# Batch 0's late chain two tiles earlier, batch 1's turn and projections inside attention, modulation 1 inside layer 0's tile loop

## Chip, cores, metric

One core of a Trainium2 chip runs the whole kernel. The metric is the device time of one execution in microseconds; the time before is the median of three runs.

## What is computed

Two transformer layers over x of shape (2, 512, 256): 2 batches of 512 tokens, width 256. Each layer normalises, applies a modulation (a shift, a scale and a gate per batch, from a 256 x 1536 matrix), runs causal attention with 16 heads of 16, and a mixture of experts (layer 0: 8 experts, top 2, hidden 176, SiLU; layer 1: 16 experts, top 4, hidden 512 before gating, clipped and gated by a sigmoid). Inputs and outputs are float32.

```python
mod = (_silu(L0_c) @ L0_wmod).reshape(2, 6, 1, -1)
h = _layernorm(x) * (1 + ca) + sa
x = x + ga * attention(h)          # causal, 16 heads
h = _layernorm(x) * (1 + cb) + sb
x = x + gb * mixture_0(h)          # top 2 of 8
...                                # layer 1: the same with biases, mixture_1 top 4 of 16
```

## The kernel before

Five engines run five hand-written queues (`@block.sync`, `gpsimd`, `scalar`, `vector`, `tensor`), joined by semaphores only. What stands where in a queue is written by hand in Python, so an instruction can be late for its own wait or for that of the one ahead of it.

**Attention.** A `fill` is one projection (`FILLS`, 12 to a layer): q and k of a batch for eight heads (a *unit*: 0 and 1 are batch 0's, 2 and 3 batch 1's) or the values of two token tiles. A fill needs the batch's normalised rows turned (`turn_batch(l, 0, b)`, transposes on TensorE, moved out by ScalarE in `move_transposed`). ScalarE reads a q or k fill out of its bank twice (`move_fill`), VectorE splits it in three bf16 parts (`split_fill`) and reads layer 1's value fills itself. `spread_unit` then copies the parts into `big` with 6 DMAs a side, 12 to a unit.
The work goes by 8 groups of 4 heads, two to a unit. For each group TensorE computes scores by query in 6 chunks (`scores_by_query`), VectorE takes their maxima (`maxima`, L1131) and splits them (`split_maxima`, L1136 and L1137), TensorE turns them, VectorE copies them to `mT` (`move_maxima`) and SP sends them as two small DMAs into the rows of the unit (`send_maxima`, L498). Period p of the attention loop then computes the scores by key of group p in 10 chunks on the two banks `ps[4]` and `ps[5]` (L1649; ScalarE takes the exponential of each, L830), with the scores by query of group p + 2 between them, and weighs the values of group p - 1. Chunk 0 of a period waits for the rows of maxima of its group, and for a group of a new unit the scores by query wait for all 12 copies.

**Mixture.** The tokens are sorted into tiles of 128 rows of one expert, 15 for each batch in layer 0 (`PART`), 47 in layer 1. Step s of the tile loop turns tile s (`pe_x`, L1835), multiplies tile s - 1 by its first matrix (`pe_h`: a bias matmul L1850, then L1853), turns the hidden rows of s - 2 (`pe_hT`, L1862) and computes the output of s - 3 (`pe_y`, L1874). GpSimd gathers the rows of tile s + 4 when tile s has been turned (L696); SP stores results (L578). Batch 0's tiles come first. In the loop's shadow stands batch 1's gating and, from step 21, *batch 0's late chain*: GpSimd gathers batch 0's results (`gather_result`, L628, before the gathers of tiles 22 and 23), VectorE combines them with x (`combine`, L1016 to L1030), takes statistics, GpSimd takes the root (`inverse_root`, L624), VectorE normalises (L1002), TensorE turns the batch (step 26) and projects (`FILL_STEPS`: steps 27, 28, 30 and 31; the two value fills after the loop).

**Layer 1's modulation** is computed from `wmods[1]`, loaded by SP when the projection of batch 0 is done: `modulation_columns(1)` (L1528) before `places` (L1797, the table of which token stands at which place), and `modulation_rows(1)` (L1539) in step 0. SP keeps the rows in DRAM (`keep_rows`) and broadcasts them to all partitions (`spread_rows`, L521, 1 MB into `modbc`).

## Time and profile before

| | |
|---|---|
| median of 3 runs | 634.12 us (630.45 to 634.54) |
| profiled execution | 631.48 us |
| its span on the core | 629.5 us |
| mean granted TensorE clock | 0.911 |
| TensorE busy | 517.1 us, 82% |
| VectorE busy | 368.1 us, 58% |
| ScalarE busy | 248.2 us, 39% |
| GpSimd busy | 236.7 us, 38% |

The span runs from 0 to 629.5 us: attention 0 to about 147, mixture 0 to 263.4, attention 1 to about 400, mixture 1 to the end. A busy share is a mean over these stages; what an edit is worth is read from the wait that ends last at its place. PE is TensorE, PEld its weight loads, DVE VectorE, ACT ScalarE, POOL GpSimd, and SPq the DMA queue of SyncE.

### The profile page before, as it was taken

What the parts mean: (1) busy time and instruction counts of PE and PEld (TensorE: products, weight loads), DVE (VectorE), ACT (ScalarE), POOL (GpSimd) and SP (SyncE); (2) the same over time, 40 slices, a digit from 0 to 9 for tenths busy, and PEclk for the clock granted to TensorE, in tenths of its full rate; (3) what the DMA queues carried; (4) which work ended last, traced back from release to release, by engine and by line L of the source; (5) the groups of instructions that cost most, each with busy time, mean ns of one, the idle gap of its engine ahead of it and who ended that gap; (6) DMA issues with size and microseconds to landing.
All of it is one profiled execution on the core that took longest, in us unless ns stands there. A gap on an engine that the chain in (4) does not pass through costs nothing.

```text
span 629.5 us, 9922 instructions
## 1 busy us (share of the span) xinstructions
PE 517.1 (82%) x3222; PEld 344.8 (55%) x3222; DVE 368.1 (58%) x857; ACT 248.2 (39%) x546; POOL 236.7 (38%) x240
## 2 busy tenths in 40 slices
PE   4987879997899958953979898745699999999970
PEld 3454546556588847632546455545366666666640
DVE  4559766644565445655767864489954445445433
ACT  1425536660233313300546565414244444444330
POOL 2223220010343461242403600140458777777650
PEclk9999979997799989965989999955699999999995
DMA  8887260058142441785525803640334454454446
GB/s 295 102 104 102 36 135 3 12 234 277 34 143 94 123 129 60 104 153 120 69 33 78 294 2 138 248 197 28 105 71 82 80 84 74 77 84 75 69 48 209
DMA packets 36658, 69.30 MB, mean 110 GB/s; under 512 B 7172, under 2 KB 29140, under 8 KB 35720
## 3 DMA queue, kind: packets, MB, share of 16 engines
q0 software_dynamic: 14832, 32.00, 28.2%
q1 hardware_dynamic: 21496, 36.69, 19.2%
q8 instruction: 28, 0.46, 0.3%
q14 instruction: 14, 0.11, 0.1%
q10 hardware_dynamic: 288, 0.05, 0.0%
HBM read 39.84 MB, written 16.01 MB: 89 GB/s over the span
## 4 chain that ended last, share of the span: by engine, by line
PE 63%; DMA 14%; DVE 11%; issue 5%; ACT 3%; POOL 3%; SPq 1%; POOLq 0%; ACTq 0%; DVEq 0%
PE bank L1853 16%; PE bank L1874 9%; PE bank L1679 5%; PE bank L1649 5%; DMA big<-mT 4%; PE bank L1629 4%; PE bank L1571 3%; PE bank L1593 3%; DVE mx L1131 3%; PE bank L1835 2%; PE bank L1797 2%; PE bank L1862 2%; PE bank L1850 2%; POOL ptm L628 2%; PE bank L1632 2%
## 5 line engine op out<-in xcount | busy, mean ns | idle before, releaser
L1131 DVE TENSOR_REDUCE mx<-bank 128x4 f32<-128x512 f32 (+2 forms) x96 | 98.0, 1041 | 42.3 <-PE bank L1632 41.7
L830 ACT ACTIVATE ptm<-bank 128x512 f32<-128x512 f32 x160 | 92.9, 597 | 59.6 <-PE bank L1652 56.8
L1853 PE MATMUL bank<-big,ptm 128*128 x308 | 115.9, 499 | 0.0
L696 POOL DMA_INDIRECT ptm<-token_rows,token x77 | 76.4, 992 | 88.9 <-DVE token L1359 44.1
L706 POOL DMA_INDIRECT sums<-ptm,token x47 | 74.2, 1580 | 30.9 <-ACT ptm L909 28.3
L463 POOL DMA_DIRECT2D big<-parts x72 | 39.0, 548 | 109.3 <-PE bank L1652 40.4
L1874 PE MATMUL bank<-big,ptm 128*128 (+1 forms) x308 | 79.9, 381 | 0.0
L1649 PE MATMUL bank<-big 98*128 98x128 bf16 (+3 forms) x256 | 67.3, 307 | 15.3 <-DMA big<-mT 10.9
L1629 PE MATMUL bank<-big 96*128 96x128 bf16 (+3 forms) x256 | 64.7, 320 | 12.2 <-DMA big<-parts 6.8
L1853 PEld LDWEIGHTS bank<-big,ptm 128*128 128x128 f32 x308 | 55.3, 196 | 26.2 <-issue 23.5
L1453 DVE TENSOR_SCALAR tok<-bank 128x256 f32<-128x256 f32 x47 | 20.0, 425 | 75.2 <-PE bank L1853 73.2
L1874 PEld LDWEIGHTS bank<-big,ptm 128*128 128x128 f32 (+1 forms) x308 | 52.8, 191 | 5.7 <-issue 0.3
L892 ACT ACTIVATE ctxden<-tok 128x256 f32<-128x256 f32 x47 | 19.6, 417 | 87.1 <-DVE tok L1453 87.1
L1632 PE MATMUL bank<-constb 128*128 128x128 bf16 x256 | 52.9, 233 | 0.0
L1649 PEld LDWEIGHTS bank<-big 98*128 98x128 bf16 x256 | 25.3, 99 | 46.3 <-ACT ptm L830 17.6
L624 POOL TENSOR_TENSOR rstd<-vareps,neghalf 128x4 f32<-128x4 f32 x8 | 8.5, 1065 | 106.7 <-DVE vareps L994 106.7
L1652 PE MATMUL bank<-constb 128*128 128x128 bf16 x256 | 48.5, 222 | 0.0
L1629 PEld LDWEIGHTS bank<-big 96*128 96x128 bf16 x256 | 26.6, 104 | 28.9 <-issue 20.2
L1835 PE MATMUL bank<-consts,ptm 128*128 128x128 f32 x154 | 31.1, 285 | 13.4 <-DMA ptm<-token_rows,token 11.5
L1679 PE MATMUL bank<-ptm,big 128*32 128x128 f32 (+3 forms) x512 | 41.4, 442 | 0.7 <-issue 0.7
L1862 PEld LDWEIGHTS bank<-consts,ptm 128*128 128x128 f32 (+1 forms) x154 | 20.6, 134 | 26.7 <-issue 24.4
L1835 PEld LDWEIGHTS bank<-consts,ptm 128*128 128x128 f32 x154 | 21.4, 146 | 25.0 <-issue 10.7
(180 smaller groups left out, 851.7 us busy)
## 6 DMA issues: line engine op xcount, KB each, us to landing
big<-parts POOLq DMA_DIRECT2D x72, 128.0 KB, 6.0
big<-in_moe_dram SPq DMA_DIRECT2D x1, 6144.0 KB, 19.3
big<-in_moe_dram POOLq DMA_DIRECT2D x1, 4096.0 KB, 13.2
results<-ptm SPq DMA_DIRECT2D x30, 128.0 KB, 1.7
big<-in_moe_dram SPq DMA_DIRECT2D x1, 3456.0 KB, 12.0
big<-parts SPq DMA_DIRECT2D x24, 128.0 KB, 5.7
modbc<-modulation_rows SPq DMA_DIRECT2D x2, 1024.0 KB, 4.6
big<-in_moe_dram SPq DMA_DIRECT2D x1, 2048.0 KB, 7.8
```

The lines of the kernel that those rows point to most:

```text
L696: nc.gpsimd.indirect_dma_start(out=xt[:, i % 4, :], out_offset=None, in_=(halves[i // PART] if l == 0 else tokens_dram)[:, :], in_offset=b ...
L706: nc.gpsimd.indirect_dma_start(out=acc[i % 2][:, :], out_offset=bass.IndirectOffsetOnAxis(ap=token[:, i:i + 1], axis=0), in_=yt[:, i % 4, ...
L830: nc.scalar.activation(dst, src, ACT.Exp).then_inc(b_exp[l], 1)
L1131: nc.vector.tensor_reduce(mx[:, g % 2, :].rearrange("p (j i) -> p j i", j=HG)[:, j0:j0 + n, i], a_view(c), AX.X, ALU.max).then_inc(a_max[l ...
L1629: nc.tensor.matmul(dst[:, j, :], qr[u][0:SROWS, hl, i * P:(i + 1) * P], kr[u][0:SROWS, hl, 0:w], start=True, stop=False)
L1632: last = nc.tensor.matmul(dst[:, j, w - P:w], ident_b, causal_b, start=False, stop=True)
L1649: nc.tensor.matmul(ps[4 + c % 2][:, col:col + S - k * P], kr[u][0:MROWS, hl, k * P:(k + 1) * P], qr[u][0:MROWS, hl, k * P:S], start=True, ...
L1652: last = nc.tensor.matmul(ps[4 + c % 2][:, col:col + P], causal_b, ident_b, start=False, stop=True)
L1679: last = nc.tensor.matmul(ps[6][32 * j:32 * j + 32, k * P:S], vaug[:, b * TB + k, hg * HG + j, :], pt[:, g % 2, j, PK[k]:PK[k] + S - k * P ...
L1835: last = nc.tensor.transpose(stage_bank(l, 0, off)[:, k * P:(k + 1) * P], xt[:, r, k * P:(k + 1) * P], ident)
L1853: last = nc.tensor.matmul(dst, xtT[:, off % 2, k, :], moe_w1(l, k, e), start=False, stop=(k == KD - 1))
L1874: last = nc.tensor.matmul(dst, hidT[0:HK[l], off % 2, k, :], moe_w2(l, k, e), start=False, stop=(k == 1))
```

## The change

- **Modulation 1**: its columns go from ahead of batch 0's places to behind step 19 of the tile loop (`PART + 4`), its rows from step 0 to behind step 21; ScalarE's and VectorE's parts go with them. Its rows stand in `ctxden` instead of `parts`. The broadcast into `modbc` is issued by ScalarE at the head of period 2 of attention 1 instead of by SP ahead of the rows of maxima.
- **Batch 0's late chain**: turn at step 23 instead of 26, fills at steps 24, 24, 26 and 27 instead of 27, 28, 30 and 31; SP sends unit 0's q side behind the store of tile 21 instead of 26. The second `combine` moves from step 23 to 22, `normalise` from 25 to 23.
- **Hidden rows of layer 0** are copied out by ScalarE (`act_hT`) instead of VectorE.
- **Batch 1 in layer 1**: the turn goes from ahead of group 1's third chunk of scores into period 0 behind chunk 5 (`LATE_TURN`), the fills 6 to 11 behind chunks 6 to 9 of period 0 and 0 and 1 of period 1 (`LATE_FILLS`), in the two banks of the scores by key. VectorE takes the maxima of group 1 before it combines batch 1's results.
- **Queues**: SP sends both sides of unit 1, GpSimd none. GpSimd's first gather of layer 0 waits for the zeroing of the two halves alone; the other zeroing is waited for before layer 1's loop.
- Batch 1's slots, places and gate weights come one step earlier on VectorE.

Core of the diff:

```diff
@@ modulation 1
-        columns_bank = [ps[7], ps[2]]
+        columns_bank = [ps[7], ps[3]]
...
@@ tables of the order
-        FILL_STEPS = [12, 13, 15, 16]
+        FILL_STEPS = [9, 9, 11, 12]
...
-        TURN1 = [2, 6]
-        def fill_bank(n):
-            return ps[n] if n < 4 else ps[4 + n % 2]
+        TURN1 = 2
+        LATE_FILLS = {(0, 6): 6, (0, 7): 7, (0, 8): 8, (0, 9): 9, (1, 0): 10, (1, 1): 11}
+        LATE_TURN = (0, 5)
+        def fill_bank(l, n):
+            return ps[n] if n < 4 else ps[4 + (n + (l == 1 and n >= EARLY)) % 2]
...
@@ SP
-                spread_unit(sp, nc.sync, l, 1, (0,), spread[1])
-                if l == 1:
-                    sp.wait_ge(x_new[0], NT // 2)
-                    spread_rows(1)
+                spread_unit(sp, nc.sync, l, 1, (0, 1), spread[1])
...
-                        if i == 8:
+                        if i == SLOTS_T[0] - 9:
+                            spread_unit(sp, nc.sync, 1, 0, (0,), spread[0])
                             keep_rows(1)
-                        if i == SLOTS_T[0] - 4:
-                            spread_unit(sp, nc.sync, 1, 0, (0,), spread[0])
@@ GpSimd
-                spread_unit(pool, nc.gpsimd, l, 1, (1,), spread_by_pool[1])
...
-                pool.wait_ge(zeroed, 16 * (B + 3))
                 if l == 0:
                     pool.wait_ge(pv_ps[0], NG)
-                    pool.wait_ge(first_stored, 16)
+                    pool.wait_ge(first_stored, 16 * (B + 1))
@@ ScalarE
                 for p in range(NG):
+                    if (l, p) == (1, 2):
+                        act.wait_ge(x_new[0], NT // 2)
+                        spread_rows(act, nc.scalar, 1)
                     for c in range(NB):
...
                         exponent(p, c)
+                        if l == 1 and (p, c) == LATE_TURN:
+                            move_transposed(1, 0, [1])
+                        if l == 1 and (p, c) in LATE_FILLS:
+                            move_fill(1, LATE_FILLS[p, c])
...
-                    if l == 1 and (not known or 0 <= off - 2 < n):
+                    if not known or 0 <= off - 2 < n:
                         act_hT(ii, off - 2)
@@ VectorE, layer 1's attention
                     split_maxima(0)
+                    maxima(1, 0)
+                    move_maxima(0)
+                    maxima(1, 1)
+                    maxima(1, 2)
+                for c in range(3, NA):
+                    maxima(1, c)
+                split_maxima(1)
+                if l == 1:
                     combine(0, 2)
-                    move_maxima(0)
                     combine(0, 3)
                     statistics(1, 0, 1)
-                    maxima(1, 0)
-                    maxima(1, 1)
-                    normalise(1, 0, 1, measured=True)
-                    split_fill(1, 6)
...
@@ VectorE, layer 0's tile loop
                         if s == PART + 6:
                             combine(0, 0)
-                        if s == PART + 8:
+                        if s == PART + 7:
+                            modulation_columns(1)
                             combine(0, 1)
                             statistics(1, 0, 0)
-                        if s == PART + 10:
+                        if s == PART + 8:
                             normalise(1, 0, 0, measured=True)
...
+                        if s == PART + 11:
+                            modulation_rows(1)
@@ TensorE, attention
+                        if l == 1 and (p - (c == 0), (c - 1) % NB) in LATE_FILLS:
+                            wait_fill_read(pe, 1, LATE_FILLS[p - (c == 0), (c - 1) % NB])
                         scores_by_key(p, c)
...
+                        if l == 1 and (p, c) == LATE_TURN:
+                            pe.wait_ge(mT_ready[1], 2)
+                            turn_batch(1, 0, 1, xhat_ready[1], TB)
+                        if l == 1 and (p, c) in LATE_FILLS:
+                            pe.wait_ge(b_exp[1], NB * p + c)
+                            fill(1, LATE_FILLS[p, c])
@@ TensorE, layer 0's tile loop
-                    if s == 0:
-                        pe.wait_ge(wo_read[0], NT // 2)
-                        modulation_rows(1)
...
+                    if s == PART + 4:
+                        modulation_columns(1)
+                    if s == PART + 6:
+                        modulation_rows(1)
+                    if s == PART + 8:
+                        pe.wait_ge(rows_read, 4)
                         turn_batch(1, 0, 0, xhat_ready[1], TB)
-                    if s == PART + 12:
+                    if s == PART + 9:
                         pe.wait_ge(ld_wqkv[1], 16)
```

The order of the instructions at three places follows. A row gives the line, the operation, output and inputs, the shape, the semaphores it waits for and a count; the lines of the kernel after are a few lower or higher than before.

TensorE at the end of layer 0's attention, before: the context's turn (L1691), the columns of modulation 1 (L1528), then batch 0's places (L1797).

```order
L1691 MATMUL bank<-consts,ctxden 128x128 [waits ctx_ready0,mT_ready0,ctxden_ready0]
L1691 MATMUL bank<-consts,ctxden 128x128 x3
L1528 MATMUL bank<-silc,big 128x2 [waits silu_done,ld_mod1]
L1528 MATMUL bank<-silc,big 128x2 x7
L1797 MATMUL bank<-parts,ptm 128x16 [waits place_of]
L1797 MATMUL bank<-parts,ptm 128x16
```

After:

```order
L1692 MATMUL bank<-consts,ctxden 128x128 [waits ctx_ready0,mT_ready0,ctxden_ready0]
L1692 MATMUL bank<-consts,ctxden 128x128 x3
L1797 MATMUL bank<-parts,ptm 128x16 [waits place_of]
L1797 MATMUL bank<-parts,ptm 128x16
L1797 MATMUL bank<-parts,ptm 128x16 [waits place_of]
```

The columns have left the row between the turn and the places; nothing stands there in their stead.

TensorE in layer 1's attention, before: batch 1's turn (L1556) and the first value fill (L1587) between group 1's scores by query (L1629, L1632), with the fill in bank 2 and the scores in banks 0 and 1.

```order
L1629 MATMUL bank1<-big 128x256
L1632 MATMUL bank1<-constb 128x128
L1556 MATMUL bank4<-consts,tok 128x128 [waits feat_ready1,xhat_ready1,mT_ready1]
L1556 MATMUL bank4<-consts,tok 128x128 x3
L1556 MATMUL bank5<-consts,tok 128x128 [waits feat_ready1]
L1556 MATMUL bank5<-consts,tok 128x128 x3
L1587 MATMUL bank2<-wqkv,feat 128x256 [waits feat_ready1,v_ready1]
L1587 MATMUL bank2<-wqkv,feat 128x256 x3
L1629 MATMUL bank0<-big 128x384 [waits a_max1,spread_by_pool0,spread0]
L1632 MATMUL bank0<-constb 128x128
```

After, behind chunk 6 of period 0 (L1630 and L1633 scores by query, L1650 and L1653 scores by key, L1588 value fills):

```order
L1630 MATMUL bank0<-big 128x512
L1633 MATMUL bank0<-constb 128x128
L1588 MATMUL bank3<-wqkv,feat 128x256 [waits feat_ready1,v_ready1,b_exp1]
L1588 MATMUL bank3<-wqkv,feat 128x256 x3
L1650 MATMUL bank3<-big 128x512 [waits b_exp1,v_ready1]
L1653 MATMUL bank3<-constb 128x128
L1588 MATMUL bank2<-wqkv,feat 128x256 [waits feat_ready1,v_ready1,b_exp1]
L1588 MATMUL bank2<-wqkv,feat 128x256 x3
L1650 MATMUL bank2<-big 128x384 [waits b_exp1,v_ready1]
L1653 MATMUL bank2<-constb 128x128
L1650 MATMUL bank2<-big 128x128
L1653 MATMUL bank2<-constb 128x128
```

The fills stand between scores by key in the same two banks (2 and 3 here are `ps[4]` and `ps[5]`), and each of those scores now waits for `v_ready1` or, behind later fills, `qkf_ready1`: for the reading of the fill ahead of it. The turn stands behind chunk 5, a few rows further up.

VectorE in layer 1's attention, before: group 0's maxima and their split, then the combining of batch 1's results (L1016 on).

```order
L1131 TENSOR_REDUCE mx<-bank 128x2 [waits a_ps1] x4
L1136 TENSOR_SCALAR mneg<-mx 128x16 [waits a_max1]
L1137 SCALAR_TENSOR_TENSOR mneg<-mx,mneg 128x16 [waits dve_own]
L1016 TENSOR_SCALAR ptm<-ptm,gate 128x256 [waits acc_loaded2]
L1016 TENSOR_SCALAR ptm<-ptm,gate 128x256
L1019 SCALAR_TENSOR_TENSOR ptm<-ptm,gate 128x256 [waits dve_own]
L1019 SCALAR_TENSOR_TENSOR ptm<-ptm,gate 128x256
L1028 TENSOR_TENSOR ptm<-ptm,modbc 128x512 [waits dve_own]
L1030 TENSOR_TENSOR x<-x,ptm 128x512 [waits dve_own]
L1144 COPY mT<-bank 32x128 [waits m_tr1,x_new0]
```

After (L1135 maxima, L1140 and L1141 split, L1148 the copy to `mT`, L1020 the first instruction of combining):

```order
L1135 TENSOR_REDUCE mx<-bank 128x2 [waits a_ps1] x4
L1140 TENSOR_SCALAR mneg<-mx 128x16 [waits a_max1]
L1141 SCALAR_TENSOR_TENSOR mneg<-mx,mneg 128x16 [waits dve_own]
L1135 TENSOR_REDUCE mx<-bank 128x4 [waits a_ps1]
L1148 COPY mT<-bank 32x128 [waits m_tr1]
L1135 TENSOR_REDUCE mx<-bank 128x4 [waits a_ps1]
L1135 TENSOR_REDUCE mx<-bank 128x2 [waits a_ps1] x4
L1140 TENSOR_SCALAR mneg<-mx 128x16 [waits a_max1]
L1141 SCALAR_TENSOR_TENSOR mneg<-mx,mneg 128x16 [waits dve_own]
L1020 TENSOR_SCALAR ptm<-ptm,gate 128x256 [waits acc_loaded2]
L1020 TENSOR_SCALAR ptm<-ptm,gate 128x256
```

Group 1's six maxima and their split now stand between group 0's split and the combining, and the copy to `mT` goes ahead of the combining too. The normalising of batch 1 (L1006) follows behind two maxima of group 2.

## Rows read from the trace of the kernel before

**Rows 1.** the chain of waits, 136 to 240 us (start us, us, what)

```profile
142.41 7.92 DMA big<-in_wmod_dram
...
150.37 3.57 PE bank L1528 x16
...
167.27 3.61 PE bank L1539 x8
...
211.00 0.87 PE bank L1874 x4
...
213.13 0.88 PE bank L1874 x4
```

**Rows 2.** VectorE's timeline, 136 to 200 us (start, us, engine, line, op, out<-in, count)

```profile
149.34 1.22 DVE L1328 TENSOR_TENSOR ptm<-place,consts 128x1024 f32<-128x1024 f32 x1
...
169.19 0.42 DVE L1433 COPY ptm<-bank 128x256 f32<-128x256 f32 x1
```

**Rows 3.** TensorE's timeline, 140 to 350 us; in brackets the idle time before and its releaser

```profile
171.07 0.24 PE L1850 MATMUL bank<-ptm,ones_b 96*128 x1
...
224.95 0.44 PE L1835 MATMUL bank<-consts,ptm 128*128 128x128 f32 x2 [2.45 <-DMA ptm<-token_rows,token]
...
231.65 0.69 PE L1835 MATMUL bank<-consts,ptm 128*128 128x128 f32 x2 [3.81 <-DMA ptm<-token_rows,token]
...
263.40 3.62 PE L1587 MATMUL bank<-wqkv,feat 128*128 128x256 f32 x16
271.21 0.22 PE L1629 MATMUL bank<-big 96*128 96x128 bf16 x1 [4.20 <-DMA big<-parts]
...
292.71 1.94 PE L1556 MATMUL bank<-consts,tok 128*128 128x128 f32 x8 [10.19 <-issue]
...
333.27 0.38 PE L1649 MATMUL bank<-big 98*128 98x512 bf16 x1
```

**Rows 4.** stretches: busy PE, PEld, DVE, ACT, POOL; granted clock; DMA share; GB/s

```profile
230.00:232.00 2.00, 0.35 (x2) 0.29 (x2) 0.00 (x0) 0.00 (x0) 1.69 (x2) 0.62 0.51 149
...
236.00:238.00 2.00, 2.00 (x12) 1.76 (x11) 1.90 (x4) 0.54 (x2) 0.00 (x0) 0.67 0.17 60
```

**Rows 5.** GpSimd's timeline, 214 to 340 us

```profile
227.24 1.15 POOL L628 DMA_INDIRECT ptm<-results,slot_u  x1 [0.30 <-issue]
...
255.82 1.69 POOL L463 DMA_DIRECT2D big<-parts  x3 [12.28 <-ACT parts L798]
...
333.68 3.67 POOL L463 DMA_DIRECT2D big<-parts  x7 [21.55 <-PE bank L1652]
```

**Rows 6.** VectorE's timeline, 280 to 300 us

```profile
281.40 0.61 DVE L1016 TENSOR_SCALAR ptm<-ptm,gate 128x256 f32<-128x256 f32 x2 [1.54 <-DMA ptm<-results,slot_u]
...
289.40 0.17 DVE L994 TENSOR_SCALAR vareps<-mv 128x4 f32<-128x4 f32 x1
...
291.21 1.39 DVE L1002 TENSOR_SCALAR tok<-x,mv,rstd 128x256 f32<-128x256 f32 x4
299.26 0.76 DVE L1041 TENSOR_TENSOR big<-bank,rows 128x256 f32<-128x256 f32 x2 [6.65 <-PE bank L1587]
```

**Rows 7.** ScalarE's timeline, 303 to 305 us

```profile
303.63 0.69 ACT L797 ACTIVATE tok<-bank,qkb 128x512 f32<-128x512 f32 x1 [8.11 <-PE bank L1593]
304.22 0.68 ACT L798 ACTIVATE parts<-bank,qkb 128x512 bf16<-128x512 f32 x1
```

**Rows 8.** the chain of waits, 300 to 360 us

```profile
314.23 7.99 DMA big<-mT
...
336.69 7.15 DMA big<-mT
...
355.51 2.28 DVE mneg L1137
```

**Rows 9.** DMA issues, of the whole span and of 357 to 360 us

```profile
modbc<-modulation_rows SPq DMA_DIRECT2D x2, 1024.0 KB, 4.6
...
big<-mT SPq DMA_DIRECT2D x2, 4.0 KB, 2.9
```

136 lines of the change are left out of this document (58 added, 78 removed).

## The prediction

> **What bounds the kernel now.** I read the chain that ended last first, from the end of layer 0's attention (136 us) to layer 1's third attention period (335), since every edit lies there; then TensorE's own timeline for idle gaps, the granted clock by stretch, and the timelines of the engines that those gaps wait for. All times below are on the clock of the execution before.
>
> The reader is to see a kernel bound by TensorE where its queue runs smoothly (an expert tile of layer 0 every 2.13 us [rows 1]), and by four kinds of hole between: at the end of attention 0 the weights of modulation 1 land (142.41 + 7.92) and 3.57 us of columns come before batch 0's places; then come 3.61 us of modulation rows inside step 0 [rows 1]. In the tile loop TensorE waits 2.45 and 3.81 us for tokens that stand behind eight result gathers on GpSimd [rows 3, 5]. After the loop it waits 4.20 us for unit 0's copies and 10.19 us for batch 1's turn [rows 3]. In attention it waits for rows of maxima that land 7.99 and 7.15 us after they are sent [rows 8]. The hole of 3.81 us is followed by a stretch at 1.2 GHz (a granted clock of 0.50): the clock falls in 230 to 232 and is back in 236 to 238, some 5 us later [rows 4].
>
> **A. Start of layer 0's mixture.** The columns leave the queue in front of the places. Their gain is not the 7.92 us of the DMA: the places need the marks of VectorE, whose last instruction ends at 149.34 + 1.22 = 150.56 [rows 2]. So the places start at 150.6 instead of 153.9, 3.3 earlier, and projection and residual follow by as much (the idle time ahead of them stays, so I leave the low clock there as it is). The modulation rows behind tile 0 also go. What is late next is VectorE: its statistics stand before tile 0's copy, which starts at 169.19 [rows 2], 3.3 earlier now, so that it ends at 166.3. The first bias matmul follows at 166.5 against 171.07 [rows 3]: **-4.6**. GpSimd no longer waits for the zeroing of the sums before its first gather; TensorE is in the projection until 163, so that is worth nothing by itself. VectorE's slots one step earlier save half a us of a wait that the two table loads of ScalarE mostly fill anyway: **-0.5**. The transposes of hidden rows go from VectorE to ScalarE, some 0.42 us per 2.13 us step; ScalarE then does about 1.1 us per step and hides it.
>
> **B. Tiles 19 to 29, with the turn three steps earlier.** The columns now run behind step 19 (16 small matmuls; about 1.7 us at full clock, the 3.57 being at half) and the rows behind step 21 (3.5). These 5.2 us fall where TensorE waited for tile 22 and 23: tile 22 no longer waits, and tile 23 still comes at 231.65, since its gather stands behind the last result gather (227.24 + 1.15) [rows 3, 5], with an idle time of 1.9 instead of 3.81. Then batch 0's late chain is bare: the last results land about 2 us after that gather, as tile 23's rows did, at 230.4. Batch 1's two combines, a copy and its statistics took from 281.40 to 289.57, of which I give 3.0 to each combine and 2.0 to the statistics; the root was over by 291.21, I take 1.3, and normalising 1.4 [rows 6]. So the turn can start at 238.1, while step 23 ends at 233.8: 4.3 us of idle time, and by the rows on the clock some 5 us at half behind it, 2.4 us. Turn 0.9, six steps of 2.13, four projections of 1.8 and the three short steps (4.0) give 263.0 + 2.4 = 265.4 for the end of the loop, against 263.4 [rows 3]: **+2.0**. Bounds: -0.7 if the clock holds; +5 if the low clock lasts 4 us longer, and the stores of results that now queue behind the rows of modulation 1 on SP hold up tile 26 for 1 us.
>
> **C. Unit 0's copies.** Two of the four projections run three steps earlier, the last ones four. SP issues its copies behind tile 21's store rather than tile 26's. Before, they are sent from 255.82 on [rows 5] and the scores that need them begin at 271.21 [rows 3], 15.4 us later at most; sent from 248 they are there by 263.5, before the loop ends. TensorE follows the loop with the two value projections (3.62). The 4.20 us of wait go [rows 3], and with them the half clock during group 0's scores, where VectorE's six maxima and split, which ended at 279.86 (281.40 less its 1.54 of idle time [rows 6]), 8.7 after the start, can run in 7.4: **-5.5**. GpSimd gives six copies of unit 1 to SP. Their issue (12 x 0.64 = 7.7 us) stays under the transfer, so this is 0, with -1 to +1.5 in layer 0.
>
> **D. Batch 1 inside the attention periods.** Group 0's maxima are split at 276.4 by B and C (279.86 before). Then on VectorE: group 1's maxima and split 6.9, to 283.3; two combines and statistics 8.0, to 291.3; two maxima of group 2 and a copy 2.1; four normalising steps 1.39 [rows 6]: 294.8. TensorE stands still for over 4 us in period 0 meanwhile, so its turn and its first projection run at half clock: 1.8 + 0.8 of ScalarE's move, to 297.4. From there each projection is a closed loop, since it shares two banks with the scores by key: projection (3.62 / 2 = 1.8 each [rows 3], one at half 3.5), read, next scores. A read by VectorE is 0.76 [rows 6], by ScalarE 1.27 (303.63 to 304.90 [rows 7]). Six projections 12.5, two reads of 0.8 and four of 1.3 give 6.8, five scores between 2.5: 319.2. The eight chunks left of period 1 take 7.7 and end at 326.9 (period 2 took from 333.27 to 336.69 + 7.15 = 343.8 with 1 us of waiting in it, so 9.6 for ten chunks with the weighing among them [rows 3, 8]). VectorE's two splittings among group 3's maxima cost 0.5. Period 2 began at 333.27 [rows 3]. Of the 6.4 gained, 3.5 are B and C's: **-2.9 + 0.5**. Bounds: -3 more if the clock is full throughout; the other end is the third rival.
>
> **E. Periods 2 and 3.** Modbc's 1 MB broadcast moves from a quiet place on SP to ScalarE at the head of period 2 (4.6 us to landing [rows 9]), just when GpSimd starts unit 3's copies, all twelve now instead of the nine it had ready (from 333.68 [rows 5]). The rows of maxima of group 3 are sent then. Such a small DMA took 7.99 and 7.15 us under these copies [rows 8]. Bounds: 2.9 us, as for the row sent in 357 to 360 [rows 9], so no stall (-1, what period 3 waited before); or until all is drained: nine copies took from 333.68 to 343.8, 1.13 each, so twelve 13.6 and the broadcast some 3.5 more, 344 where period 3 could start at 336.6 (+7). I take 340, between, plus 1 of clock, minus the 1 of before: +3.4. GpSimd's products with modbc, beside which VectorE's split took 2.28 us of waiting and work [rows 8], now fall partly into that stall: -1.4. **+2**.
>
> **Sum.** -5.1 + 2.0 - 5.5 - 2.9 + 0.5 + 2 = -9.0. The profiled execution took 631.48 us (span 629.5 and 2.0 around it), so 622.5; it lies 2.6 under the median of the three (634.12) and within their spread (630.45 to 634.54), from which the sum would give 625.1. I say 623.5, between the two. About 1% (6.3 us) is what a measurement of this kernel can tell from no change.
>
> **Rivals.**
> 1. *The rows of maxima are not held up.* For it: the row of 2.9 us, which was sent while 4 MB of weights streamed [rows 9]. Against: both rows under the small copies [rows 8]. E becomes -1 and -1.4 stays partly: 619.5. The Trainium skill would have it so ("DMA: Bandwidth & Descriptors", Queues, rings and completion order): an engine takes packets from its rings in turn, so a small DMA on SP's ring should not wait for GpSimd's backlog. Of the two rows of this trace neither agrees.
> 2. *They wait for the drain.* For it: at 343.8 the row landed when nine copies at the rate of unit 0's (15.4 / 12) were about over. Period 3 starts at 344.2, as before, and all of D is given back there; what stays is the start, less time at half clock: 626.5.
> 3. *The clock stays at half through the interleaved projections* (the other side). Place: periods 0 and 1; between projections TensorE idles 0.8 to 1.3 us in every 3 to 4. Price: five more projections 1.75 each = 8.7, and the scores and weighing of both periods, some 8 us more: 17 in all, 639.5. It decides from 12 us on. Against it: behind tile 23 the clock came back while TensorE still had short gaps in every step [rows 4].
> 4. *Moving batch 0's chain earlier brings nothing*: the turn waits for the results anyway, and TensorE loses more at step 23 than the copies save. Price: another 2 us of wait and 2 of clock: 627. Against it: the copies' 4.20 us vanish whichever step pays.
>
> **Chances.** Forecast 0.50, rival 1 0.15, rival 2 0.20, rival 3 0.05, rival 4 0.10. Faster by over 1% (under 627.8): nearly all of the forecast and rival 1, two thirds of rivals 2 and 4: 0.80. Within 1%: 0.15. Slower: 0.05. The range 615.5 to 631 takes in B, D and E at their ends singly, and leaves out rival 3 and the joint extremes.
>
> **What would show each step.** A: the first bias matmul of layer 0 near 166.5, places directly behind the context's turn. B: an idle gap of about 4 us before batch 0's turn, at granted clock 0.50 behind it; none of over 2 us at tiles 22 and 23. C: no wait for big<-parts after the loop. D: no 10 us gap; projections 3 to 4 us apart in periods 0 and 1; period 2 starting near 321 to 322 on the new clock. E: a wait of 3 to 4 us for the rows of maxima before period 3. The forecast is wrong if the loop ends later than on the old clock by more than 5, if unit 2's copies are not there when period 2 begins, or if mixture 1 (unchanged) changes its length.

## The result and the profile after

The kernel after takes 643.97 us (median of 4 runs, 640.85 to 645.23) against 634.33 beside it: a ratio of 1.0141, 95% interval 1.0084 to 1.0198. It is slower; 623.5 was forecast. Its profiled execution took 640.85 us (span 638.9, granted clock 0.91), 9.37 more than the one before. The ratios use executions in the chip's usual state only, while the medians of the table further down also hold the few that ran in its slower one, one of nine for m1 and two of twelve for s1 (640.88 and 633.95 us without them).

Three rows of the kernel before are needed that did not stand above, all of TensorE's timeline: the turn of group 0's maxima, chunk 0 of period 4 and the first tile of mixture 1.

```profile
280.00 0.27 PE L1667 MATMUL bank<-constb,mneg 128*32 128x128 bf16 x1 [1.86 <-DVE mneg L1137]
...
353.61 0.38 PE L1649 MATMUL bank<-big 98*128 98x512 bf16 x1
...
448.12 0.66 PE L1835 MATMUL bank<-consts,ptm 128*128 128x128 f32 x2 [4.70 <-DMA ptm<-token_rows,token]
```

TensorE's timeline of the kernel after. L1848 is the bias of a tile's first matmul, L1833 tile 23, L1557 a turn, L1869 the bias of a tile's output, L1588 the value projections, L1668 the turn of group 0's maxima, L1650 chunk 0 of a period's scores by key. They answer to [rows 3].

```profile
168.00 0.25 PE L1848 MATMUL bank<-ptm,ones_b 96*128 x1 [0.53 <-issue]
...
230.49 0.44 PE L1833 MATMUL bank<-consts,ptm 128*128 128x128 f32 x2 [1.14 <-DMA ptm<-token_rows,token]
...
237.18 1.94 PE L1557 MATMUL bank<-consts,tok 128*128 128x128 f32 x8 [3.35 <-DVE tok L1006]
...
262.88 0.28 PE L1869 MATMUL bank<-ptm,ones_b 96*128 x1 [1.68 <-ACT ptm L913]
...
269.48 4.47 PE L1588 MATMUL bank<-wqkv,feat 128*128 128x256 f32 x16
...
281.15 0.22 PE L1668 MATMUL bank<-constb,mneg 128*32 128x128 bf16 x1 [2.08 <-DVE mneg L1141]
...
291.26 0.61 PE L1650 MATMUL bank<-big 98*128 98x512 bf16 x1 [2.77 <-DMA big<-mT]
...
301.73 1.91 PE L1557 MATMUL bank<-consts,tok 128*128 128x128 f32 x8
...
335.00 0.38 PE L1650 MATMUL bank<-big 98*128 98x512 bf16 x1
...
349.37 0.39 PE L1650 MATMUL bank<-big 98*128 98x512 bf16 x1 [4.57 <-DMA big<-mT]
...
363.56 0.61 PE L1650 MATMUL bank<-big 98*128 98x512 bf16 x1 [3.08 <-DMA big<-mT]
...
457.49 0.66 PE L1833 MATMUL bank<-consts,ptm 128*128 128x128 f32 x2 [4.79 <-DMA ptm<-token_rows,token]
```

Six pieces between milestones, before and after, add up to the whole difference:

| piece | before | after | difference | forecast |
|---|---|---|---|---|
| to the first bias matmul | 171.07 | 168.00 | -3.1 | -5.1 |
| on to the value projections | 92.33 | 101.48 | +9.2 | +2.0 |
| on to the turn of group 0's maxima | 16.60 | 11.67 | -4.9 | -5.5 |
| on to period 2 | 53.27 | 53.85 | +0.6 | -2.4 |
| on to period 4 | 20.34 | 28.56 | +8.2 | +2 |
| on to mixture 1 | 94.51 | 93.93 | -0.6 | 0 |

(Before, the milestones stand at 171.07, 263.40, 280.00, 333.27, 353.61 and 448.12.) Mixture 1 itself is unchanged, 181.4 us in both. So the loss sits in the tile loop and in periods 2 and 3. The chain of waits after shows what is waited for in both (start, us, what; L986 is VectorE's last step of modulation 1's rows, L525 SP's `keep_rows`):

```profile
252.47 0.29 DVE ctxden L986
...
252.78 0.25 SPq L525
...
253.08 9.18 DMA results<-ptm
...
338.43 10.89 DMA big<-mT
...
354.11 9.41 DMA big<-mT
```

Modulation 1's rows end on VectorE, SP may then go on in its queue, and a store of results issued at once takes 9.18 us to land. Until it has, ScalarE has no buffer for tile 26's output, and TensorE stands still 1.68 us at 262.88. Further down two sends of maxima rows, group 3's and group 4's, take 10.89 and 9.41 us, where [rows 8] had 7.99 and 7.15 for those of groups 1 and 3. TensorE's stretches show what hangs on the first wait (columns as in [rows 4], the clock behind POOL):

```profile
186.00:190.00 4.00, 4.00 (x18) 3.27 (x17) 1.69 (x8) 1.74 (x4) 1.14 (x2) 0.59 0.13 35
262.00:264.00 2.00, 1.12 (x5) 0.77 (x5) 0.00 (x0) 0.86 (x3) 0.00 (x0) 1.00 0.21 73
266.00:268.00 2.00, 1.43 (x5) 0.69 (x4) 0.00 (x0) 0.38 (x1) 0.00 (x0) 0.50 0.00 0
268.00:270.00 2.00, 2.00 (x6) 1.55 (x6) 0.00 (x0) 0.28 (x1) 0.00 (x0) 0.50 0.19 66
301.00:303.00 2.00, 2.00 (x10) 1.63 (x9) 1.97 (x3) 0.89 (x3) 0.00 (x0) 0.50 0.00 0
312.00:314.00 2.00, 1.95 (x6) 0.64 (x4) 0.19 (x1) 0.27 (x2) 0.00 (x0) 1.00 0.00 0
```

The clock is full at 262 and at half from 266 to 270: the value projections take 4.47 us instead of 3.62. It also fell at 186 to 190, behind a wait of 1.04 us that the kernel before hasn't. GpSimd's timeline after, for [rows 5]:

```profile
216.26 0.94 POOL L625 DMA_INDIRECT ptm<-results,slot_u  x1 [3.65 <-DMA results<-ptm]
...
226.48 0.95 POOL L625 DMA_INDIRECT ptm<-results,slot_u  x1 [0.30 <-issue]
...
335.41 6.27 POOL L464 DMA_DIRECT2D big<-parts  x12 [12.73 <-PE bank L1653]
```

The results of batch 0 are still gathered in one block; the last gather is sent at 226.48 (before 227.24), though tile 0 is 3.1 us earlier. Unit 3's copies are now twelve in one go. VectorE's timeline, for [rows 6]:

```profile
280.83 0.18 DVE L1141 SCALAR_TENSOR_TENSOR mneg<-mx,mneg 128x16 bf16<-128x16 f32 x1
...
290.10 0.61 DVE L1020 TENSOR_SCALAR ptm<-ptm,gate 128x256 f32<-128x256 f32 x2
...
299.93 1.36 DVE L1006 TENSOR_SCALAR tok<-x,mv,rstd 128x256 f32<-128x256 f32 x4
```

From the split of group 0's maxima it is 9.1 us to the combining and 18.9 to the normalising (I had 6.9 and 17.0). The DMA issues of 328 to 372 us after, for [rows 9]:

```profile
big<-parts POOLq DMA_DIRECT2D x12, 128.0 KB, 9.7
modbc<-modulation_rows ACTq DMA_DIRECT2D x1, 1024.0 KB, 7.3
big<-mT SPq DMA_DIRECT2D x8, 4.0 KB, 5.2
```

A 128 KB copy took a median of 9.7 us to land and the broadcast 7.3, against 4.6 in [rows 9].

What did the two late sends share the DMA engines with? GpSimd issues the 4 MB of weights for mixture 1 right behind unit 3's copies, at 341.68. The view of DMA queues gives packets, MB and share of the engines; q0 is GpSimd's queue, q1 SP's. After, 358 to 361 us:

```profile
q0 software_dynamic: 41, 1.34, 104.4%
q1 hardware_dynamic: 41, 0.01, 1.2%
```

Before, 357 to 360 us, then 360 to 361 us:

```profile
q0 software_dynamic: 48, 1.57, 121.8%
...
q1 hardware_dynamic: 64, 0.01, 5.4%
```

After, the packets of group 4's rows go one for one with packets of 33 KB, and those are the weights: from 352 us on hardly anything else moves on GpSimd's queue (3.74 MB in 128 packets to 362). So group 4's send, with its 9.41 us, stood beside the weights and not beside the copies. And the send of 2.9 us of [rows 9], group 5's, was issued at 358.5, when the last weights were moving: its 64 packets all went in the microsecond behind them. It does not show that weights let rows pass. Group 4's own send of before (347.21) went out 1.0 us ahead of the weights (348.20) and landed in 4.0 us; after, it went out 12 us behind them.

### The profile page after: what moved, and what is told of

The parts are those of the page before. It is cut to its first block, busy times and chain, and to the rows that moved or that the text cites. A ratio compares the mean times of both kernels' runs of the same rounds, so it can differ in the third digit from the quotient of the medians.

```text
span 638.9 us, 9919 instructions
## 1 busy us (share of the span) xinstructions
PE 524.4 (82%) x3222; PEld 348.0 (54%) x3222; DVE 355.2 (56%) x827; ACT 257.6 (40%) x576; POOL 230.5 (36%) x228
## 4 chain that ended last, share of the span: by engine, by line
PE 42%; DVE 11%; DMA 6%; ACT 2%; issue 1%; SPq 0%; POOL 0%; POOLq 0%; DVEq 0%; ACTq 0%
PE bank L1851 12%; PE bank L1872 7%; DMA big<-mT 3%; PE bank L1650 3%; PE bank L1630 3%; PE bank L1680 2%; PE bank L1594 2%; PE bank L1797 2%; PE bank L1860 2%; PE bank L1833 2%; PE bank L1848 2%; DMA results<-ptm 1%; DVE mx L1135 1%; DMA sums<-ptm,token 1%; PE bank L1588 1%
## 5 line engine op out<-in xcount | busy, mean ns | idle before, releaser
L1135 DVE TENSOR_REDUCE mx<-bank 128x4 f32<-128x512 f32 (+2 forms) x96 | 98.0, 1041 | 43.6 <-PE bank L1633 43.1
L1650 PE MATMUL bank<-big 98*128 98x128 bf16 (+3 forms) x256 | 69.5, 315 | 26.2 <-DMA big<-mT 15.0
L1872 PE MATMUL bank<-big,ptm 128*128 (+1 forms) x308 | 81.9, 389 | 0.0
L1630 PE MATMUL bank<-big 96*128 96x128 bf16 (+3 forms) x256 | 67.3, 329 | 12.5 <-DVE mx L1135 8.9
L464 POOL DMA_DIRECT2D big<-parts x60 | 32.5, 549 | 90.4 <-PE bank L1653 31.3
L1650 PEld LDWEIGHTS bank<-big 98*128 98x128 bf16 x256 | 25.9, 101 | 60.9 <-ACT ptm L826 17.8
L1633 PE MATMUL bank<-constb 128*128 128x128 bf16 x256 | 54.5, 239 | 0.0
L1653 PE MATMUL bank<-constb 128*128 128x128 bf16 x256 | 49.6, 226 | 0.0
L1630 PEld LDWEIGHTS bank<-big 96*128 96x128 bf16 x256 | 27.6, 108 | 29.7 <-issue 21.5
L1833 PE MATMUL bank<-consts,ptm 128*128 128x128 f32 x154 | 31.1, 285 | 10.9 <-DMA ptm<-token_rows,token 6.5
L1442 DVE COPY ptm<-bank 128x256 f32<-128x256 f32 x30 | 12.7, 423 | 40.8 <-PE bank L1833 37.6
```

Of the source, the lines that this page charges most:

```text
L1135: nc.vector.tensor_reduce(mx[:, g % 2, :].rearrange("p (j i) -> p j i", j=HG)[:, j0:j0 + n, i], a_view(c), AX.X, ALU.max).then_inc(a_max[l ...
L1630: nc.tensor.matmul(dst[:, j, :], qr[u][0:SROWS, hl, i * P:(i + 1) * P], kr[u][0:SROWS, hl, 0:w], start=True, stop=False)
L1633: last = nc.tensor.matmul(dst[:, j, w - P:w], ident_b, causal_b, start=False, stop=True)
L1650: nc.tensor.matmul(ps[4 + c % 2][:, col:col + S - k * P], kr[u][0:MROWS, hl, k * P:(k + 1) * P], qr[u][0:MROWS, hl, k * P:S], start=True, ...
L1653: last = nc.tensor.matmul(ps[4 + c % 2][:, col:col + P], causal_b, ident_b, start=False, stop=True)
L1833: last = nc.tensor.transpose(stage_bank(l, 0, off)[:, k * P:(k + 1) * P], xt[:, r, k * P:(k + 1) * P], ident)
```

## The experiments

Eighteen kernels, each held against the kernel before on its own chip, with five rounds. "Ratio" is that comparison; 0.001 is 0.63 us. Medians of different rows can be from different chips, so pairs are compared by ratio. n2, q2 and r3 have the broadcast on ScalarE behind chunk 5 of period 0, as m1 has it; s2 has it on SP, as the kernel before.

| run | edit | median us | ratio (95%) |
|---|---|---|---|
| m1 | after, broadcast early | 641.36 | 1.0070 (1.0035 to 1.0105) |
| m2 | after, SP's loop order of before | 638.18 | 1.0048 (1.0024 to 1.0072) |
| m3 | after, batch 1's order undone | 649.63 | 1.0206 (1.0159 to 1.0253) |
| m4 | m2, chain undone | 637.43 | 1.0026 (0.9997 to 1.0054) |
| n1 | before, modulation 1 moved | 631.72 | 0.9971 (0.9936 to 1.0006) |
| n2 | before, batch 1's order | 651.83 | 1.0275 (1.0238 to 1.0311) |
| n3 | m1 and m2 | 635.17 | 1.0018 (0.9987 to 1.0050) |
| n4 | n3, chain undone | 635.07 | 1.0015 (0.9986 to 1.0043) |
| q1 | m4, batch 1's order undone, broadcast on SP | 638.03 | 1.0049 (1.0021 to 1.0077) |
| q2 | n2, unit 1 by SP | 638.27 | 1.0055 (1.0025 to 1.0086) |
| q3 | n3, unit 3 sent later | 636.51 | 1.0024 (1.0002 to 1.0047) |
| q4 | n1, chain one step earlier | 630.77 | 0.9930 (0.9905 to 0.9956) |
| r1 | q1, unit 1's k side on GpSimd | 630.10 | 0.9884 (0.9836 to 0.9931) |
| r2 | n3, unit 1's k side on GpSimd | 634.73 | 0.9960 (0.9925 to 0.9995) |
| r3 | q4, batch 1's order, queues mended | 631.46 | 0.9938 (0.9898 to 0.9978) |
| r4 | after, rows kept behind all stores | 636.90 | 1.0007 (0.9974 to 1.0039) |
| s1 | after, all queues mended | 635.24 | 0.9969 (0.9934 to 1.0005) |
| s2 | s1 without batch 1's order, broadcast on SP, unit 1's k side behind the root | 629.43 | 0.9885 (0.9849 to 0.9921) |

**SP's queue in the tile loop (m2, r4).**

```diff
@@ m2
-                        if i == SLOTS_T[0] - 9:
+                        if i == SLOTS_T[0] - 4:
                             spread_unit(sp, nc.sync, 1, 0, (0,), spread[0])
-                            keep_rows(1)
+                    keep_rows(1)
```

> The kernel after, with SP's order of before in the tile loop: unit 0's q copies behind the store of tile 26 instead of tile 21, and the rows of modulation 1 kept behind all stores. Theory P (the last tiles are late because their stores stand behind the copies and the rows on SP; ScalarE waits 2.66 us for one, TensorE 1.68, 0.57 and 0.20, and the clock falls to half behind it, which costs 2.01 instead of 1.03 twice and 4.47 instead of 3.62): the value projections start at 264.5 to 265.5 instead of 269.48, and the time is 4 to 5 us less, 639. Rival Q (the q copies are then late and bring a wait ahead of group 0's scores back, some 2 us of the 4.20 of before): 641 to 642. Rival N (group 0's scores wait for copies as long as they gained): no change, 643.5.

The second run, later, moved `keep_rows(1)` alone and left the q copies behind tile 21.

> The kernel after, with one move: SP keeps the rows of modulation 1 behind all stores instead of behind the q copies at the store of tile 21. The q copies stay there. Both mends together gave 5.8 us. Theory JJ (the stores of tiles 22 to 25 wait on SP for VectorE's rows of step 26, issued at 252.78, and then land late since unit 0's copies are under way): 2 to 4 us of it, 640 to 642. Rival KK (it is the transfer of the q copies alone that makes the stores late, whenever they are issued): no change, 643.5.

m2 came out as theory P had it (638.18). Moving the rows alone takes the ratio from 1.0141 to 1.0007 (8.5 us by ratio, 7.1 by medians), at least as much as both together (1.0048) and more than theory JJ allowed. TensorE's timeline of r4 at the loop's end:

```profile
263.58 0.28 PE L1869 MATMUL bank<-ptm,ones_b 96*128 x1 [0.57 <-ACT ptm L913]
...
264.68 3.62 PE L1588 MATMUL bank<-wqkv,feat 128*128 128x256 f32 x16
268.13 0.22 PE L1630 MATMUL bank<-big 96*128 96x128 bf16 x1
```

From the first bias matmul (166.90) to the value projections it is 97.8 us instead of 101.5; these are at full clock, and the scores of group 0 follow without a gap: the 4.20 us of [rows 3] are gone. The store of tile 22 still stands behind the six q copies and takes 8.3 us to land, but it is issued at 248.91 instead of 253.08, and ScalarE no longer waits for it. So it was the wait on SP, not the copies: rival KK falls. Between the two profiled executions 3.7 us lie in the loop and 0.8 behind it, up to the turn of group 0's maxima; 5.9 more lie in the rest of attention 1, and what ties those to the edit is open (r4's profiled execution is the fastest of its twelve).

**The broadcast (m1) and both (n3).**

```diff
                 for p in range(NG):
-                    if (l, p) == (1, 2):
-                        act.wait_ge(x_new[0], NT // 2)
-                        spread_rows(act, nc.scalar, 1)
                     for c in range(NB):
                         exponent(p, c)
+                        if (l, p, c) == (1, 0, 5):
+                            act.wait_ge(x_new[0], NT // 2)
+                            spread_rows(act, nc.scalar, 1)
```

> The kernel after, with one move: ScalarE issues the 1 MB broadcast into modbc behind chunk 5 of period 0 of attention 1 instead of at the head of period 2. Theory S (the loss of the change in periods 2 and 3 is the broadcast's: it is in the queues together with unit 3's twelve copies and holds up the rows of maxima of groups 3 and 4, waits of 4.57 and 3.08 us in the trace after): both waits go mostly, period 4 starts some 6 us earlier against period 2, and the time is about 637. Rival R (the twelve small copies alone hold the rows up, as in the kernel before): the waits shrink by the broadcast's own share at most, 1 to 3 us, 641 to 643. Rival W (the broadcast only gives the wait to something else, such as GpSimd's products): no change, 643.

> The kernel after with both mends of its sends at once: SP's order of before in the tile loop, and the broadcast behind chunk 5 of period 0. Alone they gave 5.8 and 2.6 us. Theory S (two separate losses, and the wait at period 3 or 4 in the trace of the first mend, 4.17 us, goes with the broadcast): the two add up, 634 to 636, with no wait over 2.5 us for the rows of maxima in periods 3 and 4. Rival T (the twelve copies hold the rows up whatever else is sent, once period 2 comes earlier): about 637.5.

m1 gave 2.6 us by medians, which is rival R's range, and 4.5 by ratio, between R and theory S; its interval overlaps that of the kernel after, so the times alone do not settle it. The sends of rows in its chain of waits:

```profile
340.38 7.95 DMA big<-mT
...
351.57 9.20 DMA big<-mT
```

The first is 2.9 us shorter than after, the second hardly. So the broadcast has a part in the wait of period 3, and not in that of period 4: in m1 too, group 4's send stands beside the weights (3.28 MB in 100 packets from 352 to 360). The mends of m1 and m2 add up in n3 by medians (8.8 us for 2.6 and 5.8), not quite by ratio (7.8 for 4.5 and 5.9).

**Unit 3 later (q3).** GpSimd waits for `m_rows[1][1]` at 64 (group 3's rows landed) before unit 3's copies.

> The kernel after with both mends of the sends (635.2), and besides GpSimd's twelve copies of unit 3 wait until the rows of maxima of group 3 have landed. Theory Z (small transfers sent behind a burst of copies wait for the burst, 1.99 us of wait at period 3; the copies have a whole period of slack before group 6's scores need them): the wait at period 3 goes, 633 to 634, unless the rows of group 4 now meet the copies instead, as Rival AA has it: no change, 635, with 3 to 4 us of wait at period 4.

Rival AA held: the wait at period 3 went, and came back larger at period 4, since copies and weights now went out together ahead of group 4's rows. In TensorE's timeline:

```profile
360.79 0.61 PE L1651 MATMUL bank<-big 98*128 98x512 bf16 x1 [7.25 <-DMA big<-mT]
```

**Batch 0's late chain (m4, n4, q4).** The edit restores `FILL_STEPS = [12, 13, 15, 16]`, the turn at `PART + 11`, `combine(0, 1)` at `PART + 8` and `normalise` at `PART + 10`; q4 has all of it one step earlier, on n1.

> The kernel after with batch 0's late chain at its places of before (turn at step 26, projections at steps 27, 28, 30 and 31, combine and normalise as before) and SP's order of before, modulation 1 still behind steps 19 and 21. To be held against the kernel with SP's order alone mended, which differs only by the chain. Theory C (the earlier chain costs a wait of 3.35 us at step 23 and 2.7 us of half clock, and saves the wait of 4.20 for unit 0's copies with its half clock): within 2 us of that kernel, 638 to 641. Rival D (the earlier chain is a plain loss, since its turn waits for results and the copies' wait would be hidden anyway): 3 us or more faster than that kernel, 635 to 636. Rival E (the chain gains as predicted): 3 us or more slower than it, 642 to 644.

> As the kernel with both mends of the sends, and batch 0's late chain at its places of before. Theory C (the chain's move is worth nothing either way, as in the pair with SP's order mended alone: 637.4 against 638.2): within 1 us of the kernel with both mends. Rival D: 3 us or more faster than it; rival E: 3 us or more slower.

> The kernel before with modulation 1 moved (631.7 alone) and batch 0's late chain one step earlier instead of three: turn at step 25, projections at steps 26, 27, 28 and 30, SP's copies of unit 0 behind the store of tile 25. In the trace with modulation 1 alone the scores of group 0 wait 4.24 us for unit 0's copies. Theory BB (one step earlier does not yet make the turn wait for batch 0's results, and takes about 2 us off that wait): 629.5 to 630.5. Rival CC (the stores of the last tiles fall behind the copies on SP and give it back): 631 to 633.

m4 against m2 is 1.0026 to 1.0048, n4 against n3 1.0015 to 1.0018, and s2 against r1 (below) 0.9885 to 0.9884: no pair shows a worth for three steps earlier. One step earlier (q4, 0.9930 against 0.9971) is at most a small gain, since the intervals overlap. The wait for unit 0's copies does go with the earlier projections rather than with SP's place: m2, with the q copies late again, waits 0.91 us for them, m4 with the old chain 3.97.

**Modulation 1 alone (n1)**, on the kernel before, rows kept behind all stores, broadcast as before:

```diff
-                    modulation_columns(1)
                     places(batch_tiles[0], table_room(0))
...
+                    if s == PART + 4:
+                        modulation_columns(1)
+                    if s == PART + 6:
+                        modulation_rows(1)
```

> The kernel before with modulation 1 alone moved: columns behind step 19 and rows behind step 21 of the tile loop, rows kept by SP behind all stores, the broadcast from SP as before. Theory A (the first bias matmul comes 3 to 4 us earlier, and the 5.2 us of columns and rows fall into the waits for tiles 22 and 23, so the loop ends 3 to 4 us earlier): 631.5 to 632.5. Rival H (tiles 22 and 23 wait for gathers of results that wait for stores and not for TensorE, so what was gained at the start is given back there, and the waits were no free room): no change, 634.5 to 636. Rival I (the rows' handling on ScalarE and VectorE in the late loop delays the turn of batch 0): 637.

The median is 2.3 us lower, the interval just reaches 1: theory A by the trace (mixture 1 starts 4.6 us earlier than before), not settled by the times alone.

**Batch 1's order (m3, n2, q2).** m3 undoes it on the kernel after, n2 and q2 make it on the kernel before.

> The kernel after with batch 1's turn and projections and VectorE's order in attention 1 as before (turn and six projections ahead of group 1's third chunk of scores, combining ahead of group 1's maxima); everything else as after. Theory L (batch 1 inside the periods gained only about 1 us against the old order, since turn and projections ran in a closed loop at 3.3 to 4 us each behind waits for maxima at half clock; the loss of the change lies elsewhere): 644 to 646. Rival K (interleaving itself costs, by its waits and the half clock from 281 to 307): faster than after, 638 to 641. Rival G (interleaving gains the 2.9 us of the prediction, and more): 647 to 650.

> The kernel before with batch 1's part alone changed: turn and projections inside attention periods 0 and 1, group 1's maxima ahead of the combining, and the broadcast into modbc issued by ScalarE behind chunk 5 of period 0. Undoing this part on the kernel after cost 5.7 us. Theory G (interleaving is a gain wherever it stands, 5 to 6 us): 629 to 630. Rival J (most of its gain on the kernel after came from a late broadcast or from what else is changed there; alone it is worth the 2.4 us predicted or less): 632 to 635.

m3 went rival G's way, with an interval that overlaps that of the kernel after, and n2 against every theory: the same part seemed to gain 4 to 6 us on one kernel and cost 17 on the other. TensorE's row of n2 at group 2's first scores by query, then GpSimd's:

```profile
310.87 0.27 PE L1643 MATMUL bank<-big 96*128 96x128 bf16 x1 [18.89 <-issue]
```

```profile
301.19 1.03 POOL L622 TENSOR_TENSOR rstd<-vareps,neghalf 128x4 f32<-128x4 f32 x1 [14.92 <-DVE vareps L1002]
302.19 3.29 POOL L465 DMA_DIRECT2D big<-parts  x6
```

Group 2's scores need unit 1. GpSimd's six copies of it stand behind the root for batch 1, which stands behind the statistics that the new order moved behind group 1's maxima. The kernel after avoids that by giving them to SP. Does it cost nothing there?

> The kernel before with batch 1 inside attention periods 0 and 1 and the early broadcast, as in the run that took 651.8, and besides with both sides of unit 1 sent by SP as in the kernel after. In that run TensorE waited 18.89 us ahead of group 2's first scores, since GpSimd's six copies of unit 1 stand behind its root for batch 1's statistics, which the new order makes late. Theory U (that queue is the whole cause): 636 to 638, and no wait over 4 us in period 0. Rival V2 (the new order costs nothing by itself once the queue is mended): 632 to 635. Rival Y (the wait has another cause): 648 or more.

> The kernel after with three parts undone: batch 1's order in attention 1 (with the broadcast back on SP), batch 0's late chain, and SP's order in the tile loop. Against the kernel before it has modulation 1 in the tile loop, the hidden rows copied out by ScalarE, unit 1 sent by SP alone, the earlier slots and the earlier first gather. Modulation 1 alone gave 631.7. Theory V (the rest is worth nothing, and it is batch 1 inside the periods that costs what the kernel with all mends, 635.1, lacks against 631.7): 631 to 632.5. Rival X (the rest costs: six more copies in SP's queue, ScalarE's copies ahead of others): 634 to 636.

Theory U held for q2 (1.0055, 14 us less), but q1 said that a kernel without batch 1's order, chain and SP order is slow as well, more so than rival X had it. VectorE's row at the combining of batch 1, and the DMA issues of 262 to 296 us:

```profile
284.96 0.61 DVE L1019 TENSOR_SCALAR ptm<-ptm,gate 128x256 f32<-128x256 f32 x2 [5.42 <-DMA ptm<-results,slot_u]
```

```profile
big<-parts SPq DMA_DIRECT2D x12, 128.0 KB, 6.9
...
ptm<-results,slot_u POOLq DMA_INDIRECT x8, 8.6
```

**Unit 1 back on GpSimd (r1, r2).**

```diff
-                spread_unit(sp, nc.sync, l, 1, (0, 1), spread[1])
+                spread_unit(sp, nc.sync, l, 1, (0,), spread[1])
...
                     for n in range(half_results, 2 * half_results):
                         gather_result(n)
+                    spread_unit(pool, nc.gpsimd, 1, 1, (1,), spread_by_pool[1])
                     inverse_root(1, 0, 1)
```

r1 has the copies behind the root, as before; r2, r3 and s1 ahead of it, as shown.

> As the run with batch 1's order, the chain and SP's order undone (638.0), and besides unit 1's k side back on GpSimd behind its root, as before. In that run VectorE waited 5.42 us for the results of batch 1 against 1.54 before, and the gathers of results took 8.6 us to land against 4.6. Theory DD (SP's twelve copies of unit 1 share the DMA queues with the eight gathers of results; six of them behind the gathers do not): the wait is back at 1.5 us and the time at that of modulation 1 alone, 631 to 632.5. Rival EE (ScalarE's copies of the hidden rows or the earlier slots are the rest's cost): 636 to 638.

> The kernel after with three mends: SP's order in the tile loop, the early broadcast, and unit 1's k side on GpSimd between its gathers of results and its root. With the first two it took 635.2. Theory DD (the copies of unit 1 in SP's queue also hold up the rows of maxima of group 0, which landed 8 us after they were sent): 632 to 633.5. Rival FF (in the new order nothing waits for the results or those rows for long, so nothing changes): 635.

The same two views of r1:

```profile
281.64 0.62 DVE L1019 TENSOR_SCALAR ptm<-ptm,gate 128x256 f32<-128x256 f32 x2 [1.73 <-DMA ptm<-results,slot_u]
```

```profile
big<-parts SPq DMA_DIRECT2D x7, 128.0 KB, 5.4
...
ptm<-results,slot_u POOLq DMA_INDIRECT x8, 4.6
```

With six copies fewer in flight the gathers of results land in 4.6 us instead of 8.6 and the wait falls from 5.42 to 1.73. The time falls from 1.0049 to 0.9884: 7.9 us by medians, 10.5 by ratio, of which that wait is 3.7. (The edit gives layer 0's unit 1 back as well. Attention 0 shows no gain from it: the first gates come at 144.78 in r1 and at 142.76 in q1. From the turn of group 0's maxima to mixture 1 r1 is 5.6 us shorter.) In the new order, where the results are wanted later, r2 gives 3.7 by ratio (1.0018 to 0.9960, intervals that overlap) and 0.4 by medians, so by the times alone rival FF is not excluded. Its trace shows theory DD's wait gone all the same: chunk 0 of period 0 waited 4.81 us for group 0's rows in n3, and does not wait in r2:

```profile
285.43 0.63 PE L1651 MATMUL bank<-big 98*128 98x512 bf16 x1
```

That unit 1 on SP costs 10.5 us in the old order and up to 3.7 in the new one is also a likely reason why the new order looked like a gain in m3, though no run shows it alone: undoing it there brought the results of batch 1 back to where SP's twelve copies hold them up (gathers of 9.1 us).

**What is left for batch 1's order (r3, s1, s2).**

> The fastest kernel so far (modulation 1 moved, late chain one step earlier, 630.8) with batch 1 inside attention periods 0 and 1 as in the kernel after, the early broadcast, and unit 1's k side on GpSimd ahead of its root. Theory GG (batch 1 inside the periods gains once no queue stands in its way): 627 to 629. Rival HH (it is worth nothing by itself: what it saves in the wait for the turn goes into waits of the scores for VectorE, the closed loop and the late rows of groups 3 and 4): 630 to 632. Rival II (a loss of its own): 633 or more.

> The kernel after with all of its own plan kept (modulation 1 in the loop, the chain three steps earlier, q copies behind tile 21, batch 1 inside the periods), and only its queues mended: rows of modulation 1 kept behind all stores, the broadcast behind chunk 5 of period 0, unit 1's k side on GpSimd ahead of its root. Theory LL (the whole loss was in the queues, and these mends add up): 631 to 633, as the same plan on the kernel before with the chain one step earlier (631.5). Rival MM (the early broadcast or unit 1 on GpSimd meets something else here): 635 or more.

> The kernel after without batch 1's new order: modulation 1 in the loop, the chain three steps earlier with q copies behind tile 21, ScalarE's copies of hidden rows, rows of modulation 1 kept behind all stores, the broadcast from SP as before, unit 1's k side on GpSimd behind its root. It differs from the run that took 630.1 (ratio 0.988) by the chain and the place of the q copies alone. Theory NN (the chain is neutral, as in the two pairs before): 629.5 to 631. Rival OO (with the rows kept late the early q copies end the wait for unit 0's copies of some 4 us, and the chain gains at last): 627 to 629.

On q4 it changes nothing (0.9938 against 0.9930, rival HH). On the kernel after with its queues mended, 635.24 us and so on rival MM's side, it costs 5.3 us: s1 0.9969, s2 0.9885, intervals that do not meet. (The two differ in the sender of the broadcast and in unit 1's place at the root too, which go with the orders; no run parts them.) The two stand level at the turn of group 0's maxima (134.7 and 134.6 us behind the first gates) and differ by 0.9 at the turn of group 2's. TensorE's rows at periods 3 and 4, of s1:

```profile
340.46 0.39 PE L1651 MATMUL bank<-big 98*128 98x512 bf16 x1 [1.87 <-DMA big<-mT]
...
352.72 0.53 PE L1651 MATMUL bank<-big 98*128 98x512 bf16 x1 [2.69 <-DMA big<-mT]
```

of s2:

```profile
338.62 0.39 PE L1643 MATMUL bank<-big 98*128 98x512 bf16 x1 [0.67 <-DMA big<-mT]
...
348.49 0.38 PE L1643 MATMUL bank<-big 98*128 98x512 bf16 x1
```

s1 waits 4.56 us for rows of maxima there, s2 0.67. With all of unit 3 ready at period 2 GpSimd sends twelve copies in one burst and the 4 MB of weights right behind (issued at 336.6 in s1, 343.1 in s2). The rows of group 3 fall into the copies, those of group 4 into the weights: in s1 they are sent at 343.1, 6.5 us behind the weights, and take 9.0 us to land; in s2 they are sent at 342.1, 1.0 us ahead of the weights, and take 4.0. s2 and r1 beat the kernel before, by 7.3 us each, and the kernel after by more; which of the two is better isn't told by 0.9885 against 0.9884.

## Why the prediction was wrong

- **A, -5.1: direction right, size 2 too large.** The places came 1.6 us earlier (152.20), since attention 0 and the ranks ran 1.6 late, and the slots one step earlier, booked as -0.5, put VectorE's work ahead of a tile's copy: 1.04 us of wait and a clock of 0.59 at 186 to 190. In the three kernels with those slots that I compared, tile 10 comes some 2 us later behind tile 6 than in n1. That is read from traces; no run isolated it.
- **B, +2.0: the step that failed first, +9.2.** Two terms were mis-sized. I let the gathers of results move with the start of the mixture; their first waits for a store, and the block ended only 0.8 us earlier, so the turn came at 237.18 instead of 233. And I priced the stores behind modulation 1's rows on SP at 1 us ("hold up tile 26 for 1 us"), as a bound and not in the sum: r4 shows 7 to 8.5 us for that one line, 3.7 of it in the loop by the traces and 0.8 in the half clock behind it. The wait of 4.3 us foretold for the turn was 3.35.
- **C, -5.5: near, -4.9**; the 0.85 of value projections at half clock covers the difference. But it came from the earlier projections, not from SP's earlier place (m2's wait of 0.91), and what it saved was spent in B.
- **D, -2.4 in all: +0.6.** The turn came 20.7 us behind the split of group 0's maxima instead of 18.4: chunk 0 waited 2.77 us for the rows of group 0, sent behind SP's twelve copies of unit 1, a wait that r2 is without. From the turn to period 2 it took 33.3 where I had 32.1; the closed loop of projection, read and scores is as foretold. The step that failed is unit 1 on SP, whose issue "stays under the transfer, so this is 0": r2 puts it at 0.4 to 3.7 us in this order, r1 at 7.9 to 10.5 in the old one. And the order itself, forecast to gain, costs 5.3 once the queues are mended (s1 against s2). I had looked at what the copies wait for, not at who shares the way with them.
- **E, +2: +8.2, the largest miss together with B.** The rows were held up as in the forecast for period 3 (4.57 us of wait, forecast 3 to 4), from a start 13 us later, but so they were for period 4 (3.08 us), where I had booked nothing. The mechanism was right for period 3. For period 4 it was another: the 4 MB of weights stand behind the copies, and group 4's send went out behind them. I had taken the 2.9 us of [rows 9] for proof that weights let a send pass, and its packets had moved only when the weights were over.
- **The rivals.** 1 is refuted: the rows of maxima took 7.95 to 10.89 us in the chains shown above. A small send does not wait for the other queue to drain, but it does not pass for nothing either: after, its packets went one for one with the weights' packets (41 and 41). By the Trainium skill's rule ("DMA: Bandwidth & Descriptors", Queues, rings and completion order) an engine serves its rings in turn, packet by packet. The trace agrees, by those 41 and 41 packets; what I had left out is that every turn given to the weights moves 33 KB. 2 came nearest in mechanism, though not in time. 3, the slower side, did not occur: the turn and first projection ran at 0.50 (301 to 303), the later ones at 1.00 (312 to 314, as an example). 4 is borne out as to the chain: three pairs show no gain from it. That the change could be slower through queues was in none of them: its parts stood in my text as bounds of single terms (+5 in B, +7 in E), which I left out as "joint extremes"; both came. With all these queues mended (s1) the plan is at 0.9969 (interval to 1.0005), so the queues are the whole loss against the kernel before; some 7 of the 9 us forecast did not come even so.

What stays open: the slots' 2 us, where the rest of r4's gain falls, whether ScalarE's copies of hidden rows help (r1 is better than n1, 0.9884 against 0.9971, with overlapping work and several edits between them), and how the time of m2's median (638.2) stands to its profiled execution (633.2), the fastest of its 12 runs: milestones are read from one execution, and gains of 1 or 2 us in them are not proved by it.

## What to carry to other kernels

When a step is moved, ask of each of its waits what stands behind it in the same queue: one `wait` for VectorE ahead of unrelated stores cost 7 to 8.5 us (r4), more than moving modulation 1 gained by itself (n1, 2.3 by medians). DMA copies and weight loads that are "off the path" take the way from small transfers on it; issue them behind the small send, not ahead of it (4.0 us against 9.0 for the same rows). When a row of the profile shows a fast transfer, look at what else moved while its own packets did. And measure a part both alone on the kernel before and undone on the kernel after: here the two answers were +17 and -4 us for the same part, and a queue explained the first and bears on the second.
